# Attention chunks of 128/128/68 rows, and row maxima split on GpSimd before they are turned

### What does this kernel compute?

```python
h = tok(x, W, b)                                # 16x16 patches, 196 rows of 256 per image
h = concatenate([h, txt], axis=1)               # 32 images of T = 324 rows, 256 columns
h = h + attn(layernorm(h), Wq, bq, ...)         # 16 heads of 16, causal mask, softmax
h = h + ffn(layernorm(h), w_gate, w_up, w_down) # 256 -> 704 -> 256

def ffn(x, w_gate, w_up, w_down):
    # fp4_linear rounds both operands to FP4 (E2M1) with one scale per 16 values
    hidden = silu(fp4_linear(x, w_gate)) * fp4_linear(x, w_up)
    return fp4_linear(hidden, w_down)
```

### Which lines change?

- Keys lie in chunks of 128, 128 and 68 rows, and the queries of the `max` pass in chunks of 68, 128 and 128. The tiles grow from 108 to 128 partitions.
- The row maxima are split on GpSimd, 128 partitions x 24 values, into three bf16 parts; TensorE turns the parts in one bf16 transpose, ScalarE copies them to SBUF, and the SP queue writes them into `qst` with three DMAs a half. The sign comes from the constant rows of `kst`. Before, VectorE split the turned maxima and ScalarE's queue wrote them.
- The small products mean x rstd of both norms move from VectorE to GpSimd.
- All five step lists are new. In the prologue GpSimd splits the first patches ahead of its large memsets.
- In stage B the last chunk of the hidden columns, 64 of 128 rows, carries the quantised values twice, against the hi part of the down weights in the one half and the lo part in the other: 17 matmuls in place of 18, with a second, smaller GpSimd product for the copy.

```diff
-CH = T // NC
+KEYS = [(0, 128), (128, 256), (256, T)]
+QUERIES = [(0, 68), (68, 196), (196, T)]
+TWO_MINUS_ONES = -(1.0 + 2.0 ** -8 + 2.0 ** -9 - 2.0 ** -16)
...
 PE_STEPS = [
-    ("max", 2, 0, 2), ("attend", 1, 0), ("tok", 2), ("max", 2, 6, 2), ("attend", 1, 1), ("attend", 1, 2),
-    ("xnT", 0), ("exp", 2, 3), ("max", 0, 0, 8), ("exp", 2, 0), ("tok", 1), ("xnT", 1), ("tok", 1), ("exp", 2, 2),
...
-    ("max", 2, 8, 2), ("v", 2), ("exp", 1, 2), ("neg", 1), ("proj", 0), ("proj", 1), ("exp", 1, 3),
+    ("max", 0, 0, 8), ("xnT", 0), ("xnT", 1), ("max", 1, 0, 4), ("qk", 0), ("tok", 1), ("max", 2, 0, 2),
+    ("exp", 2, 3), ("qk", 1), ("exp", 2, 1), ("max", 2, 6, 2), ("attend", 1, 0), ("attend", 1, 1), ("exp", 2, 0),
...
+    ("attend", 0, 0), ("exp", 1, 3), ("turnback", 1), ("attend", 0, 1), ("attend", 0, 2), ("exp", 1, 0), ("v", 2),
+    ("neg", 1), ("proj", 0), ("exp", 1, 1), ("proj", 1),
 ]
...
 SP_STEPS = [
-    ("piece in",), ("text",), ("patches in",), ("stack", 0, 0), ("stack", 0, 2), ("stack", 1, 0), ("stack", 2, 0),
-    ("stack", 1, 2), ("x2 store",), ("stack", 2, 2), ("h1 store",), ("piece out",),
+    ("piece in",), ("neg out", 0), ("text",), ("stack", 0, 0), ("stack", 1, 0), ("patches in",), ("stack", 0, 2),
+    ("stack", 2, 0), ("x2 store",), ("stack", 1, 2), ("stack", 2, 2), ("neg out", 1), ("h1 store",), ("piece out",),
 ]
...
+                    elif step[0] == "neg out":
+                        half = step[1]
+                        sp.wait_ge(attp_free, Uses(k).at(("neg", half)) + 1)
+                        for c, (q0, q1) in enumerate(QUERIES):
+                            of = slice(c * NPART * H // 2, (c + 1) * NPART * H // 2)
+                            sp.dma_start(qst[other][ROWS:ROWS + NPART, half * H // 2:(half + 1) * H // 2, q0:q1],
+                                         negturned[half][of, 0:q1 - q0]).then_inc(negmax_in[half], 16)
...
+                def split_maxima(half):
+                    count = 2 * (n - 1) + half + 1
+                    m, r, to = maxima[half][:], maxrest[half][:], maxparts[half]
+                    pool.wait_ge(maxp_free, Uses(k).at(LAST_MAX[half]) + 1)
...
+                    pool.tensor_copy(to[:, :, 0, :], m).then_inc(max_part_done[0], 1)
+                    pool.wait_ge(max_part_done[0], count)
+                    pool.tensor_tensor(r, m, to[:, :, 0, :], ALU.subtract).then_inc(max_part_done[1], 1)
+                    pool.wait_ge(max_part_done[1], count)
+                    pool.tensor_copy(to[:, :, 1, :], r).then_inc(max_part_done[2], 1)
+                    pool.wait_ge(max_part_done[2], count)
+                    pool.tensor_tensor(to[:, :, 2, :], r, to[:, :, 1, :], ALU.subtract).then_inc(max_split, 1)
...
-                def neg(step):
...
-                    dve.tensor_scalar(to[:, 0, :], mT, -1.0, None, ALU.mult).then_inc(neg_done[0], 1)
...
-                def store_neg(half):
...
-                        act.dma_start(qst[other][ROWS + part:ROWS + part + 1, half * H // 2:(half + 1) * H // 2, :],
-                                      negparts[half][:, part, :]).then_inc(negmax_in[half], 16)
+                def keep_neg(step):
...
+                    act.activation(negturned[half][:], attp[0:NPART * NM, 0:P // 2].bitcast(BF16),
+                                   ACT.Copy).then_inc(attp_free, 1)
...
                 def turn_maxima(step):
                     claim(step)
-                    pe.wait_ge(maxp_free, uses.at(LAST_MAX[step[1]]) + 1)
-                    pe.transpose(attp[:, 0:CH], maxima[step[1]][:], ident[0:CH, 0:CH]).then_inc(attp_ready, 1)
+                    half = step[1]
+                    pe.wait_ge(max_split, 2 * (n - 1) + half + 1)
+                    pe.transpose(attp[0:NPART * NM, 0:P // 2].bitcast(BF16),
+                                 maxparts[half][:].rearrange("p c a h -> p (c a h)"), identb[:]).then_inc(attp_ready, 1)
...
+                    pool.tensor_tensor(blocks(hq[t % 2][:, FF:FP]), blocks(q[:, FULL * P:FF]),
+                                       spread(scale[:, FULL * P // QB:NB_H], P, NB_H - FULL * P // QB), ALU.mult)
                     pool.tensor_tensor(blocks(hq[t % 2][:, 0:FF]), blocks(q[:]), spread(scale[:], P, NB_H),
                                        ALU.mult).then_inc(hq_done, 1)
...
-                    for a, w in ((hqT_hi, wd_hi), (hqT_hi, wd_lo), (hqT_lo, wd_hi)):
+                    for a, w, chunks in ((hqT_hi, wd_hi, FULL), (hqT_hi, wd_lo, FULL + 1), (hqT_lo, wd_hi, FULL + 1)):
```

More of the change, by code:

```diff
@@ L299, in phase_a @@
         patches_hi, patches_lo = (sb(f"patches_{a}", [P, KT, NPATCH], F32R) for a in ("hi", "lo"))
[L300 to L308, removed]
+        h0 = [sb(f"h0_{i}", [P, NC, D]) for i in range(2)]
+        h0b = [sb(f"h0b_{i}", [P, NC, D]) for i in range(2)]
+        stats = sb("stats", [P, NC, 6])
+        bn_seen = sb("bn_seen", [P, 1])
+        meanvar = sb("meanvar", [P, NC, 2])
+        vareps = sb("vareps", [P, NC])
+        rstd = sb("rstd", [P, NC])
+        xn = sb("xn", [P, NC, D])
+        xshift, negmean = (sb(a, [P, NC]) for a in ("xshift", "negmean"))
         xnT_hi, xnT_lo = (sb(f"xnT_{a}", [P, KD, T], F32R) for a in ("hi", "lo"))
@@ L312, in phase_a @@
         parts = sb("parts", [P, NPART, 4, T], BF16)
-        vblk = [sb(f"vblk{i}", [CH, NC, H, VW]) for i in range(2)]
+        vblk = [sb(f"vblk{i}", [P, NC, H, VW]) for i in range(2)]
         qst = [sb(f"qst{i}", [P, H, T], BF16) for i in range(2)]
@@ L321, in phase_a @@
         wo = room[1][:, KD * D:2 * KD * D].rearrange("p (k d) -> p k d", d=D)
-        maxima = [sb(f"maxima{i}", [CH, P]) for i in range(2)]
         NM = H // 2 * NC
[L324 to L328, removed]
+        maxima = [sb(f"maxima{i}", [P, NC, H // 2]) for i in range(2)]
+        maxrest = [sb(f"maxrest{i}", [P, NC, H // 2]) for i in range(2)]
+        maxparts = [sb(f"maxparts{i}", [P, NC, NPART, H // 2], BF16) for i in range(2)]
+        negturned = [sb(f"negturned{i}", [NPART * NM, P], BF16) for i in range(2)]
+        QW = 4 * sum(queries_from(c) for c in range(NC))
+        probs = sb("probs", [P, 4, QW])
         attT = sb("attT", [P, 4, T])
-        rden = sb("rden", [CH, NC, H])
-        att = sb("att", [CH, NC, D])
+        rden = sb("rden", [P, NC, H])
+        att = sb("att", [P, NC, D])
         attnT_hi, attnT_lo = (sb(f"attnT_{a}", [P, KD, T], F32R) for a in ("hi", "lo"))
[L333 to L337, removed]
+        h1 = sb("h1_rows", [P, NC, D])
+        x2_stats = sb("x2_stats", [P, NC, 6])
+        x2_meanvar = sb("x2_meanvar", [P, NC, 2])
+        x2_vareps, x2_rstd, x2_shift, x2_negmean = (sb(f"x2_{a}", [P, NC])
+                                                    for a in ("vareps", "rstd", "shift", "negmean"))
         NB2 = NC * D // QB
-        x2_amax, x2_scale, x2_long, x2_inv = (sb(f"x2_{a}", [CH, NB2]) for a in ("amax", "scale", "long", "inv"))
-        x2n = sb("x2_n", [CH, NC * D])
+        x2_amax, x2_scale, x2_long, x2_inv = (sb(f"x2_{a}", [P, NB2]) for a in ("amax", "scale", "long", "inv"))
+        x2n = sb("x2_n", [P, NC * D])
         x2_t = x2_out = x2n
@@ L394, in phase_a @@
         xshift_done = sem("xshift_done")
+        negmean_done, x2_negmean_done = sem("negmean_done"), sem("x2_negmean_done")
         attp_ready = sem("attp_ready")
         attp_free = sem("attp_free")
-        neg_done = [sem(f"neg{i}_done") for i in range(NPART)]
+        max_part_done = [sem(f"max_part{i}_done") for i in range(NPART)]
+        max_split = sem("max_split")
         rden_done = sem("rden_done")
@@ L407, in prob_lo @@
         def prob_lo(kc, head):
-            return 4 * sum(T - CH * i for i in range(kc)) + head * (T - CH * kc)
+            return 4 * sum(queries_from(i) for i in range(kc)) + head * queries_from(kc)
         def lin_of(k, step):
@@ L430, in _, with store @@
                 sp.dma_start(dst if dst in (wqk, wv, wo) else dst[:], src).then_inc(const_in, 16)
-            sp.sem_inc(h1_stored, 16)
+            sp.sem_inc(h1_stored, 32)
+            sp.wait_ge(cleared, 3)
             def body(k):
                 n, p, other = k.it, k.par, 1 - k.par
+                def store(to, rows, done):
+                    sp.dma_start(to[0:2 * P].rearrange("(c r) d -> r c d", r=P), rows[:, 0:2, :]).then_inc(done, 16)
+                    sp.dma_start(to[2 * P:T], rows[0:LAST, 2, :]).then_inc(done, 16)
                 def piece_of_weights():
@@ L443, in text @@
                     wait(sp, h0b_done, n)
[L444 to L447, removed]
+                    sp.dma_start(h0[other][PATCH_ROWS:P, 1, :],
+                                 txt[n + 1, 0:P - PATCH_ROWS, :]).then_inc(txt_in[other], 16)
+                    sp.dma_start(h0[other][0:LAST, 2, :],
+                                 txt[n + 1, P - PATCH_ROWS:NTEXT, :]).then_inc(txt_in[other], 16)
                 def stack_rows(part, t):
@@ L497, in _, with split_patches @@
```

(87 more changed lines are left out.)

207 lines of the change are left out of this document (101 added, 106 removed).

### Where does the old version spend its time?

The page is one execution under the profiler, slowest core; times in us unless marked ns, Lnnn a source line. Parts: engine busy times, 40 slices in busy tenths (PEclk is TensorE's granted clock), DMA queues, the critical chain, the costliest instruction groups (busy, mean ns, idle before and its releaser), DMA issues. The chain is left out here.

```text
span 1877.0 us, 37904 instructions
## 1 busy us (share of the span) xinstructions
PE 1714.9 (91%) x14552; PEld 1429.2 (76%) x14552; DVE 1596.7 (85%) x3188; ACT 941.2 (50%) x1646; POOL 810.5 (43%) x971
## 2 busy tenths in 40 slices
PE   4699999999999999999999999873999999999998
PEld 3577777777777777777777777553899999999997
DVE  5669888988989898889889888743999999999997
ACT  1256566665656665665556556532333333333332
POOL 5445565565556555655655564420221222221221
PEclk8899999999999999999999999875999999999999
DMA  3644564565456456645654564302111111111111
GB/s 106 90 78 91 100 106 88 100 101 106 79 104 106 96 94 103 104 84 104 104 100 93 100 105 74 60 22 72 54 55 60 60 57 60 60 54 60 60 57 46
DMA packets 140649, 152.45 MB, mean 81 GB/s; under 512 B 20278, under 2 KB 135606, under 8 KB 140470
## 3 DMA queue, kind: packets, MB, share of 16 engines
q1 hardware_dynamic: 133558, 149.02, 40.4%
q10 hardware_dynamic: 6912, 1.00, 0.5%
HBM read 51.25 MB, written 34.01 MB: 45 GB/s over the span
## 5 line engine op out<-in xcount | busy, mean ns | idle before, releaser
L870 ACT ACTIVATE probs<-expp 108x648 f32<-108x648 f32 (+2 forms) x512 | 363.1, 709 | 386.9 <-PE expp L1014 288.8
L647 DVE TENSOR_REDUCE maxima<-maxp 108x2 f32<-108x648 f32 (+2 forms) x448 | 414.8, 926 | 131.7 <-PE maxp L990 129.8
L549 POOL TENSOR_SCALAR_AFFINE_SELECT probs<-probs 108x432 f32<-108x432 f32 (+1 forms) x512 | 240.2, 474 | 356.3 <-ACT probs L870 356.0
L987 PE MATMUL maxp<-kst,qst 96*108 96x108 bf16 (+2 forms) x1536 | 267.2, 266 | 58.4 <-DVE maxima L647 33.7
L1230 POOL TENSOR_TENSOR hq<-q_b,scale_b 128x704 f32<-128x704 f32 x81 | 113.0, 1395 | 472.1 <-DVE q_b L1287 472.1
L1014 PE MATMUL expp<-qst,kst 99*108 99x324 bf16 (+2 forms) x1536 | 236.8, 263 | 24.7 <-ACT probs L870 23.9
L987 PEld LDWEIGHTS maxp<-kst,qst 96*108 96x108 bf16 x1536 | 162.3, 131 | 120.8 <-DVE maxima L647 73.4
L990 PE MATMUL maxp<-mask_qk,identb 108*108 108x108 bf16 (+2 forms) x896 | 216.2, 247 | 0.0
L1035 PE MATMUL attp<-probs,vblk 108*32 108x324 f32 (+2 forms) x3072 | 204.5, 363 | 2.8 <-POOL probs L549 1.2
L59 PE MATMUL gu<-wgu_hi,xqT_hi 128*128 128x512 f32 (+1 forms) x486 | 191.9, 395 | 2.0 <-DVE xqT_lo L1242 2.0
L1014 PEld LDWEIGHTS expp<-qst,kst 99*108 99x108 bf16 x1536 | 148.5, 129 | 49.9 <-ACT probs L870 36.0
(11 more groups left out here) (194 smaller groups left out, 4407.0 us busy)
## 6 DMA issues: line engine op xcount, KB each, us to landing
qst<-parts SPq DMA_DIRECT2D x192, 162.0 KB, 5.3
kst<-parts SPq DMA_DIRECT2D x192, 162.0 KB, 5.3
patches<-in_xT SPq DMA_DIRECT2D x32, 588.0 KB, 3.8
h_dram<-h_rows SPq DMA_DIRECT2D x32, 324.0 KB
xq_dram<-x_n SPq DMA_DIRECT2D x32, 324.0 KB
xq<-xq_dram SPq DMA_DIRECT2D x81, 128.0 KB, 2.0
res<-h_dram SPq DMA_DIRECT2D x81, 128.0 KB, 2.1
out_rows<-ot SPq DMA_DIRECT2D x81, 128.0 KB, 1.7
```

The lines of the kernel that those rows point to most:

```text
L549: pool.affine_select(out=at, in_=at, compare_op=ALU.is_ge, fill=0.0, base=0, pattern=[[0, nh], [1, CH]], channel_multiplier=-1).then_inc(p ...
L647: dve.tensor_reduce(rowmax[half][:, h:h + nh, c].rearrange("p (a h) -> p a h", a=2), src, AX.X, ALU.max).then_inc(maxp_free, 1)
L870: act.activation(dst, expp[0:CH, 0:banks, 0:per * w], ACT.Exp, scale=SCALE).then_inc(expp_free, 1)
L987: pe.matmul(maxp[0:CH, a, x * w:(x + 1) * w], qst[other][0:ROWS, h, c * CH:(c + 1) * CH], kst[other][0:ROWS, h, 0:w], start=x == 0, stop=F ...
```

### What were the times without the change?

| | |
|---|---|
| median of 3 runs (lowest to highest) | 1873.02 us (1872.87 to 1874.58) |
| the profiled execution, its span | 1878.84 us, 1877.0 us |
| busy over the span: TensorE matmul, VectorE | 1714.9 us (91%), 1596.7 us (85%) |
| ScalarE, GpSimd | 941.2 us (50%), 810.5 us (43%) |
| stage A, from 600 to 1000 us, VectorE lines 658, 660, 663 and 665 (split of the maxima), 22 times each | mean 258, 257, 889 and 449 ns |
| stage A, same stretch, VectorE line 647 (row maxima): 108x648, 108x864 (4 heads), 108x864 (8 heads) | mean 828, 1059, 1050 ns |
| stage B, from 1300 to 1800 us, GpSimd line 1230 | 71 times, mean 1395 ns, 417.3 us idle before |

### Faster or slower?

Change in run time: +9.4%.

The changed kernel takes 2049.04 us, the median of 4 runs (2044.45 to 2056.96), against 1872.94 us before (1871.84 to 1874.58, 4 runs): ratio 1.0944, 95% interval 1.0908 to 1.0979. It is 9.4% slower.

The account below looks back on a forecast made before the run. The prediction took TensorE to bound both stages; from 1873 us it subtracted 42 for fewer columns, 16 for shortened waits and 10 for the MLP stage, giving 1805 us, range 1778 to 1845.

Parts of the forecast that it names:

- TensorE bounds both stages, so columns taken from it come off the end: Attention and MLP stages: TensorE, busy 379.3 of 400 us and 493.8 of 500, sets the time, so saved columns shorten it.
- 42 us for fewer columns: Attention stage: 588 columns a head in place of 648 in two score passes and the V product, 1.3 us an image.
- 16 us for waits of TensorE that VectorE's relief shortens: Attention stage: work moved from VectorE to GpSimd cuts TensorE's idle time, 0.5 us an image.
- 10 us for the MLP stage: MLP stage: one of 18 down products of 256 columns goes, 0.12 us for each of 81 tiles.
- The named way to the other side: Attention stage: turned maxima reach the first exponentials late by 2 us or more an image, near 1885 us; slower given 0.08.

### Why was the prediction wrong?

The prediction was 1805 us (1778 to 1845) with a chance of 0.88 for faster; the kernel took 2049.0 us, 9.4% longer than the 1872.9 us before.

**The main cause.** The queries and keys of the next image reach TensorE through twelve SBUF transfers of 162 KB an image, and the first scores of the next image wait for the last of them. In the changed kernel these transfers start later in the iteration, and the load of the next patches (588 KB) stands in the middle of them in the SP queue, so that all of them end late. The DMA engines are idle for 20.4 us of an iteration (share 0.02) and then full for 22.1 us (0.99), and TensorE, done with its work, waits 7.3 us an image. With half of the twelve transfers left out and nothing else changed the kernel took 1771.7 us and the wait was 0.5 us in 400 us. With all twelve, but the patches (and the small text loads) moved ahead of them, it took 1926.8 us: that gave 122 us back, and the engines were still full (0.94) for 18.8 us.

**The step that failed: "TensorE bounds both stages, so columns taken from it come off the end".** It was read off busy shares (379 of 400 us) and a list of waits in which the transfers had only 2.5 us. But the attention stage is a loop over images, and it had two paths of nearly one length. Along TensorE, an iteration of the kernel before takes 36.24 us, as a run with half of its stack transfers left out shows. Along the transfers it took 36.67 us: 16.24 us from the first scores to the first stack transfer, which may only overwrite its buffer after the last exponential scores that read it, and 20.44 us from there until the next first scores. The short wait meant not that the transfers were far from binding but that they came just in time: TensorE waited for them in six of eleven iterations, at most 0.5 us. The second part, from the first transfer on, gets no shorter by columns saved on TensorE; only what is saved ahead of the last exponential scores could have come off this path (argued from the two parts, no run tried it). And any lengthening of it comes on top of the iteration.

**How the second path grew, 6.5 us an iteration (43.20 against 36.67).**
- Some 2.3 us: the full stretch. The part after the first stack transfer took 22.75 us in place of 20.44; with the patches and text ahead of the stacks it took 19.59.
- Some 2.3 us: the new order. At a granted clock of 1.00 the first stack transfer comes 18.58 us after the first scores, before 16.24. This was read from the run with half of the transfers left out. TensorE has no idle time to speak of in this part (20.33 us busy of 20.40 in one iteration of the changed kernel), so it is its steps that come in another order; 0.6 us of it are the text loads that stand ahead of the transfer. Bringing the last exponential scores forward wasn't tried.
- Some 1.9 us: the clock. With the wait the first part took 20.45 us in place of those 18.58, as its first 6.3 us ran at a granted clock of 0.50 to 0.67. Filling the wait with matmuls whose results nobody reads took the kernel to 2023.8 us, 1.2 us an iteration less, and shows the size too: in the five iterations of that run that started at 1.00 this part took 18.62 us, in the three that started at 0.50 to 0.53 it took 20.72.

**The forecast gains were there, but unusable.** The prediction counted 42 us for fewer columns, 16 us for waits of TensorE that VectorE's relief shortens, and 10 us for the MLP stage. With half of the stack transfers left out of both kernels the changed one took 1771.7 us and the one before 1859.8 us: 88.1 us less, where the sum said 68. An iteration along TensorE fell from 36.24 to 33.77 us, 2.5 us where the prediction had 1.8: by the busy shares of those two runs (381.9 and 389.8 us of 400) TensorE's busy time fell by 1.7 us, where the sum had 1.3 for the columns, and its idle time by 0.8, where the sum had 0.5, as its wait for the maxima fell from 10.9 us in 400 to 3.3. The MLP stage won 11.5 us with all transfers and 6.7 without half of them, where the prediction had 10.

**The named way to the other side was a different one.** The prediction saw the danger in the turned maxima coming late to the exponentials, with 1885 us. No wait of TensorE for the stores of the turned maxima shows between 400 and 800 us of the changed kernel. With these stores taken off the SP queue and given to ScalarE's it took 2062.3 us, no less than 2049.0, as ScalarE lost 4.8 us an iteration to issuing them. The queue was the right place to look, but it was the neighbour of these stores, the load of the patches, that mattered, and the loop behind it.

**What stays open.** Ahead of the MLP stage the kernel lost 177 us, while 6.5 us for each of 32 images would be 208; the first and last iterations, where not every step runs, were not taken apart. The new order of the stack transfers among themselves was not tried apart from the rest. A kernel with both the patches moved and the last exponential scores earlier wasn't run.

### What carries over to other kernels?

In a software pipeline measure every loop from one iteration to the next, not only the busiest engine: from the release of a buffer through the transfers to the first use. Transfers that land at most 0.5 us after they are wanted, as here, are a second bound of nearly the same length, and a saving on the first bound counts only as far as it shortens the second too. A mean DMA share of 0.5 can hide 20 us of idle and 22 us of full engines; put a large load whose data are wanted late into the idle part, not among the transfers that the next iteration waits for.

### What did the runs show of the hardware?

Two things I had not expected. The wait ahead of each image cost more than itself: after one of 7.8 us the granted clock was 0.52 for 6.3 us, and 44 matmuls an image whose results nobody reads made the kernel 25 us faster. And a DMA issue is dear to a compute engine: six small stores an image kept ScalarE from its work for 4.8 us when its own queue issued them. On the SP queue each cost as much (2.2 us for three), but that queue has no other work than transfers.
